# Head of a graph-layer kernel: the first loads over two queues, the attention vector to all partitions by DMA, and the bias scalar from columns

## The chip, the cores and the metric

The kernel runs on one core of one Trainium2 chip. The metric is the device time of one execution in microseconds (us). TensorE (PE) multiplies matrices, VectorE (DVE), ScalarE (ACT) and GpSimd (POOL) work elementwise, SyncE (SP) issues most DMAs; ScalarE can issue DMAs too, from a queue of its own.

## The reference

```
Xw = X @ Wv + bv
sj = Xw @ aw[:d, 0];  si = Xw @ aw[d:, 0]
e = leaky_relu(sj[:, None, :] + si[:, :, None] + ab[0], 0.2)
alpha = A * exp(e)
transition = alpha / (sum(alpha, -1, keepdims=True) + 1e-12)
H = 0;  Xk = X
for k in range(3):
    H = H + Xk @ Wk[k] + bk[k]
    Xk = einsum('bij,bjd->bid', transition, Xk)
out = layernorm(x + relu(H))
```

x is (16, 512, 256), adj (A) is (16, 512, 512), Wv 256x256, aw 512x1, Wk 3x256x256, all f32.

## The kernel before

Sixteen batches go through one software pipeline that is written out by hand, engine by engine, with a semaphore for each step; nothing is scheduled. A batch has four tiles of 128 nodes. Each f32 product is made of three passes in a faster format: operands are split into a high and a low part, and high*high, high*low and low*high are summed (`split_product`, L380 to L382; the 256 inputs are two halves, `dt` 0 and 1, so a tile takes 6 passes and four tiles 24). Wv is never applied: its product with the two halves of aw is folded into two extra columns (SJ, SI) beside W0, so that sj and si come out of the same product as X @ W0.

Per batch PE makes `features_b` (X @ [W0, folded columns], 258 columns, 24 passes), `features_a` (X @ [W2, W1], 512 columns, 24 passes), `hop1` and `hop2` (products with the attention weights). The head, ahead of the loop, is what the change touches. In it every engine has a fixed order:

- SP issues, in this order, x of batch 0 as it lies (`x_res`, four quarters of 32 partitions, 128 KB each), Wv, W0, W2 and W1 (`wv_sb`, `w_raw`, 256 KB each), adj of batch 0 (`a_blk`, four quarters of 256 KB), then x and adj of the batches behind. ACT issues aw, bv and ab, POOL issues bk.
- PE runs zero products (`warm_up`, 6, then 4, then 3) that keep it busy while loads and splits are under way. Between them it spreads aw over the partitions (`spread_aw`, a product with ones), transposes x of batch 0 (`turn_natural`), and sums the bias rows and spreads bv (`sum_bias`). Then it waits on `folded_split` and starts `features_b`, then `spread_si`, `features_a` of batch 0, and `begin_hop1`.
- ACT copies the spread aw out of PSUM, rounds the turned x (`high_x`, L545), W0, the folded columns (L647), copies bv and the bias out, and rounds W2 W1 (L652).
- DVE makes the folded columns by four row dot products (L856; they need Wv and the spread aw), then the low part of x (`low_x`, L701, twice), the low part of the folded columns (L863, which raises `folded_split`), the scalar of the bias by two more dot products (L868), and keeps the four feature tiles (`keep_xw0`, L706). Behind that it transposes adj (`turn_adj`, L695) and multiplies it with the exponentials (`make_alpha`, L728).
- POOL makes the low part of W0 (L1003) and of W2 W1 in one instruction (L1006, which raises `wa_split`).

## Time and profile before

| | |
|---|---|
| median of 3 runs | 345.88 us (345.62 to 346.1) |
| profiled execution, its own time | 346.31 us |
| its span, first to last instruction | 344.5 us |
| mean granted TensorE clock | 0.994 |
| busy PE / DVE / ACT / POOL | 97% / 80% / 75% / 71% |
| DMA over the span | 45.83 MB, mean 133 GB/s |

The profiled execution took 1.8 us more than its span, so what moves the span is compared with 346.31 us, and the difference is then taken from the median of 345.88 us. Positions below are us from the span's start. A matmul row's length includes the drain of the array; where matmuls follow each other the distance between starts, or the row of the chain, is the cost.

### The profile page before, as it was taken

To read this page: it belongs to the slowest core of one execution; us is meant where nothing else is said; L and a number is where in the kernel's file an instruction comes from. 1 tells how busy PE (TensorE), PEld (TensorE's weight loads), DVE (VectorE), ACT (ScalarE), POOL (GpSimd) and SP (SyncE) were. 2 spreads that over 40 slices of the span, in tenths; PEclk is the share of its full clock that TensorE was granted. 3 is DMA by queue.
4 is the path that set the end of the run, shared out by engine and by line. 5 is a ranking of instruction groups with operands and counts; after the bars stand their busy time and mean duration, and the time that the engine had idled before them with its cause. 6 is when DMAs were issued, how large, how long until landed. Compare 5 with 4: busy or idle time off the path is not lost.

```text
span 344.5 us, 6868 instructions
## 1 busy us (share of the span) xinstructions
PE 335.0 (97%) x2351; PEld 311.3 (90%) x2351; DVE 274.4 (80%) x689; ACT 256.9 (75%) x603; POOL 245.2 (71%) x280
## 2 busy tenths in 40 slices
PE   8999999999999999999999999999999999999992
PEld 4879899898999999898999989899998989999992
DVE  1588899597987979798897979889797967877675
ACT  2485948769697896969689696968969695979741
POOL 2426786967779596877959687786959775686822
PEclk9999999999999999999999999999999999999997
DMA  7999935897658488776848767684737573222204
GB/s 199 196 184 186 151 66 136 127 197 124 155 133 145 127 139 192 122 169 136 146 126 146 171 122 185 132 163 118 138 95 124 141 127 100 88 61 67 61 3 122
DMA packets 85162, 45.83 MB, mean 133 GB/s; under 512 B 33411, under 2 KB 83335, under 8 KB 85128
## 3 DMA queue, kind: packets, MB, share of 16 engines
q1 hardware_dynamic: 84628, 45.13, 64.5%
q8 instruction: 18, 0.29, 0.4%
q10 hardware_dynamic: 468, 0.27, 0.2%
q14 instruction: 16, 0.13, 0.2%
q0 software_dynamic: 32, 0.00, 0.0%
HBM read 36.97 MB, written 8.42 MB: 132 GB/s over the span
## 4 chain that ended last, share of the span: by engine, by line
PE 94%; DVE 4%; issue 1%; POOLq 0%; POOL 0%; DVEq 0%
PE feat_ps L380 13%; PE feat_ps L381 13%; PE feat_ps L382 13%; PE hop_ps L434 8%; PE hop_ps L436 8%; PE hop_ps L435 8%; PE hop_ps L451 8%; PE hop_ps L454 8%; PE hop_ps L450 8%; PE feat_ps L476 2%; PE hop_ps L409 1%; DVE h L758 1%; PE si_ps L461 1%; DVE at L695 1%; DVE y L768 1%
## 5 line engine op out<-in xcount | busy, mean ns | idle before, releaser
L929 POOL TENSOR_TENSOR alpha_low<-expo,alpha_high 128x512 fp32r<-128x512 f32 x64 | 85.4, 1358 | 8.6 <-DVE alpha_high L733 8.6
L380 PE MATMUL feat_ps<-w_high,xt_high 128*128 128x512 f32 (+1 forms) x256 | 87.5, 342 | 0.3 <-DVE xw L706 0.2
L381 PE MATMUL feat_ps<-w_low,xt_high 128*128 128x512 f32 (+1 forms) x256 | 87.3, 341 | 0.0
L382 PE MATMUL feat_ps<-w_high,xt_low 128*128 128x512 f32 (+1 forms) x256 | 87.3, 341 | 0.0
L434 PE MATMUL hop_ps<-g_high,alpha_high 128*128 128x258 f32 x256 | 72.7, 284 | 0.4 <-DVE g L745 0.4
L436 PE MATMUL hop_ps<-g_high,alpha_low 128*128 128x258 f32 x256 | 72.4, 283 | 0.0
L435 PE MATMUL hop_ps<-g_low,alpha_high 128*128 128x256 f32 x256 | 72.0, 281 | 0.0
L916 POOL TENSOR_TENSOR g_low<-g,g_high 128x256 fp32r<-128x256 f32 x60 | 51.6, 860 | 28.1 <-ACT g_high L581 28.0
L451 PE MATMUL hop_ps<-g_high,alpha_low 128*128 128x256 f32 x240 | 67.1, 279 | 0.0
L454 PE MATMUL hop_ps<-g_low,alpha_high 128*128 128x256 f32 x240 | 67.1, 279 | 0.0
L450 PE MATMUL hop_ps<-g_high,alpha_high 128*128 128x256 f32 x240 | 67.0, 279 | 0.0
L768 DVE SCALAR_TENSOR_TENSOR y<-h,x_res 128x256 f32<-128x256 f32 x64 | 59.9, 935 | 3.8
L586 ACT ACTIVATE squares<-y,total 128x256 f32<-128x256 f32 x60 | 30.6, 510 | 41.0 <-DVE y L768 39.8
L380 PEld LDWEIGHTS feat_ps<-w_high,xt_high 128*128 128x128 f32 x256 | 48.7, 190 | 6.0 <-issue 0.5
L382 PEld LDWEIGHTS feat_ps<-w_high,xt_low 128*128 128x128 f32 x256 | 48.9, 191 | 5.8
L381 PEld LDWEIGHTS feat_ps<-w_low,xt_high 128*128 128x128 f32 x256 | 48.8, 191 | 5.3
L720 DVE TENSOR_TENSOR g_low<-feat_ps,g_high 128x256 fp32r<-128x256 f32 x64 | 26.5, 417 | 31.9 <-ACT xw L551 30.2
L434 PEld LDWEIGHTS hop_ps<-g_high,alpha_high 128*128 128x128 f32 x256 | 48.4, 189 | 0.6 <-DVE g L745 0.6
L435 PEld LDWEIGHTS hop_ps<-g_low,alpha_high 128*128 128x128 f32 x256 | 48.6, 190 | 0.0
L436 PEld LDWEIGHTS hop_ps<-g_high,alpha_low 128*128 128x128 f32 x256 | 48.4, 189 | 0.0
L451 PEld LDWEIGHTS hop_ps<-g_high,alpha_low 128*128 128x128 f32 x240 | 45.1, 188 | 0.8
L450 PEld LDWEIGHTS hop_ps<-g_high,alpha_high 128*128 128x128 f32 x240 | 45.0, 188 | 0.7
(88 smaller groups left out, 682.6 us busy)
## 6 DMA issues: line engine op xcount, KB each, us to landing
a_blk<-in_adj_dram SPq DMA_DIRECT2D x64, 256.0 KB, 5.3
x_res<-in_x_dram SPq DMA_DIRECT2D x64, 128.0 KB, 2.7
out_dram<-y SPq DMA_DIRECT2D x60, 128.0 KB, 2.9
x_blk<-in_x_dram SPq DMA_DIRECT2D x56, 128.0 KB, 4.3
si_row<-si_nodes SPq DMA_DIRECT2D x13, 256.0 KB, 3.6
w_raw<-in_L_gnn_Wk_dram SPq DMA_DIRECT2D x3, 256.0 KB, 4.2
wv_sb<-in_L_gnn_Wv_dram SPq DMA_DIRECT2D x1, 256.0 KB, 3.7
out_dram<-y SPq DMA_DIRECT2D x4, 64.0 KB, 1.8
```

Source lines behind the costliest of these rows:

```text
L380: pe.matmul(ps, xh, w_high[:, dt, c0:c1], start=(dt == 0), stop=False)
L381: pe.matmul(ps, xh, w_low[:, dt, c0:c1], start=False, stop=False)
L382: mm = pe.matmul(ps, xl, w_high[:, dt, c0:c1], start=False, stop=(dt == DT - 1))
L434: pe.matmul(ps[:, 0:D + 2], ah, g2_high[:, j, :], start=(j == 0), stop=False)
L435: pe.matmul(ps[:, 0:D], ah, g2_low[:, j, :], start=False, stop=False)
L436: mm = pe.matmul(ps[:, 0:D + 2], al, g2_high[:, j, :], start=False, stop=(j == NT - 1))
L450: pe.matmul(ps, ah, g1_high[:, j, :], start=(j == 0), stop=False)
L451: pe.matmul(ps, al, g1_high[:, j, :], start=False, stop=False)
L454: mm = pe.matmul(ps, ah, g1_low[:, j, :], start=False, stop=(j == NT - 1))
L768: dve.scalar_tensor_tensor(out=y[:, b.slot, t, :], in0=h[:, t % 2, :], scalar=0.0, in1=x_res[:, b.slot, t, :], op0=ALU.max, op1=ALU.add, a ...
L916: pool.tensor_tensor(g1_low[:, t, :], g1[:, t, :], g1_high[:, t, :].bitcast(F32), ALU.subtract).then_inc(g1_split, 1)
L929: pool.tensor_tensor(alpha_low[:, n.slot, j, :], expo[:, j, :], alpha_high[:, n.slot, j, :].bitcast(F32), ALU.subtract).then_inc(alpha_spl ...
```

## The change

It edits only the head.

- Loads. SP issues quarters 0 and 1 of x and of adj of batch 0, ACT issues quarters 2 and 3 of both. ACT's order is now: two quarters of x, aw broadcast from DRAM to all 128 partitions (`aw_row`, 256 KB written), bk, aw as columns (`aw_col`, 4 values per partition), bv as columns (`bv_col`, 2 values), ab, the activation table, two quarters of adj, and only then its computing.
- aw. `spread_aw` on PE and the copy out of PSUM on ACT are gone; the row dot products wait for the DMA (`aw_loaded`).
- The bias scalar. bv . (aw_low_half + aw_high_half) was two dot products over 256 elements behind a product with ones; now DVE adds the two columns of aw and multiplies them with bv's columns (2 elements per partition) ahead of the folded dot products, and PE sums over the partitions by a product with ones of one column (`sum_bias_dot`).
- Warm-ups are 6 and 4 in place of 6, 4 and 3.
- DVE's order: the low part of the folded columns stands between the two `low_x`.
- W2 W1: ACT rounds them in two halves, DVE makes the low part of half 0 ahead of `keep_xw0`, POOL that of half 1; PE waits for each half in `split_product`.

```diff
-WARM_UPS = (6, 4, 3)
+WARM_UPS = (6, 4)
...
-            load_res(FIRST)
+            load_res(FIRST, range(NQ // 2))
...
-            load_a(FIRST)
+            load_a(FIRST, range(NQ // 2))
...
-            def spread_aw():
-                pe.wait_ge(bias_ones_made, 1)
-                pe.wait_ge(aw_loaded, 16)
-                pe.matmul(aw_ps, ones[0:1, :], aw_sb[:, :], start=True, stop=True).then_inc(aw_spread, 1)
...
-                pe.matmul(bv_ps, ones[0:1, :], bv_sb[:, :], start=True, stop=True).then_inc(bias_summed, 1)
+            def sum_bias_dot():
+
+                pe.wait_ge(bias_part_made, 1)
+                pe.matmul(bias_dot_ps, ones[:, :], bias_part[:, :], start=True, stop=True).then_inc(bias_dot_made, 1)
...
-            act.dma_start(aw_sb[:, :], aw.rearrange("e o -> o e")).then_inc(aw_loaded, 16)
-            act.dma_start(bv_sb[:, :], bv.rearrange("(o e) -> o e", o=1)).then_inc(bv_loaded, 16)
+            for q in range(NQ // 2, NQ):
+                act.dma_start(x_res[q * Q:(q + 1) * Q, FIRST.slot], res_d[FIRST.at, q]).then_inc(res_loaded[FIRST.slot], 16)
+            act.dma_start(aw_row[:, :, :].rearrange("p m e -> p (m e)"),
+                          aw.rearrange("e o -> (o e)").partition_broadcast(P)).then_inc(aw_loaded, 16)
+            act.dma_start(bk_rows[:, :], bk).then_inc(bk_loaded, 16)
+            act.dma_start(aw_col[:, :, :], aw.rearrange("(h p t) o -> p h (t o)", h=2, t=DT)).then_inc(aw_columns_loaded, 16)
+            act.dma_start(bv_col[:, :], bv.rearrange("(p t) -> p t", t=DT)).then_inc(bv_loaded, 16)
...
+            dve.wait_ge(aw_columns_loaded, 16)
+            dve.tensor_tensor(aw_sum[:, :], aw_col[:, 0, :], aw_col[:, 1, :], ALU.add).then_inc(aw_summed, 1)
+            dve.wait_ge(aw_summed, 1)
+            dve.wait_ge(bv_loaded, 16)
+            dve.tensor_tensor_reduce(column_scratch[:, :], bv_col[:, :], aw_sum[:, :], 1.0, 0.0, ALU.mult, ALU.add,
+                                     bias_part[:, :]).then_inc(bias_part_made, 1)
...
-            dve.wait_ge(aw_kept, 1)
+            dve.wait_ge(aw_loaded, 16)
...
+            dve.wait_ge(wa_high_made, 1)
+            dve.tensor_tensor(w_low[:, 0, 0:WA], w_raw[:, 0, 0:WA], w_high[:, 0, 0:WA].bitcast(F32),
+                              ALU.subtract).then_inc(wa_split[0], 1)
```

On PE, from its first product of the head to the first pass of `features_b` (L380), this stood before (L461 is the spread of aw, L466 and L468 are the bias rows and bv):

```order
L476 MATMUL feat_ps<-warm 128x512 x6
L461 MATMUL si_ps<-aw_sb,ones 128x512
L476 MATMUL feat_ps<-warm 128x512 x4
L409 MATMUL hop_ps<-ident,x_res 128x128 x8
L466 MATMUL hop_ps<-bk_rows,ones 128x256
L468 MATMUL hop_ps<-bv_sb,ones 128x256
L476 MATMUL feat_ps<-warm 128x512 x3
L380 MATMUL feat_ps<-w_high,xt_high 128x258
```

And in the same place of the changed kernel:

```order
L475 MATMUL feat_ps<-warm 128x512 x6
L409 MATMUL hop_ps<-ident,x_res 128x128 x8
L462 MATMUL hop_ps<-bk_rows,ones 128x256
L467 MATMUL si_ps<-bias_part,ones 128x1
L475 MATMUL feat_ps<-warm 128x512 x4
L380 MATMUL feat_ps<-w_high,xt_high 128x258
```

The transposes of x moved up behind the first six warm-ups, and a one-column product that waits for DVE stands ahead of the last four.

On DVE, behind the four folded dot products, this stood before, down to the first transposes of adj (L868, L872 and L875 make the bias scalar):

```order
L701 TENSOR_TENSOR xt_low<-hop_ps,xt_high 128x512 x2
L863 TENSOR_TENSOR w_low<-w_raw,w_high 128x2x2
L868 ISA scratch,dots<-bv_row,aw_row 128x256
L868 ISA dots 128x1
L868 ISA scratch,dots<-bv_row,aw_row 128x256
L868 ISA dots 128x1
L872 TENSOR_TENSOR dots<-dots 128x1
L875 TENSOR_TENSOR bias_row<-dots,ab_col 128x1
L706 TENSOR_TENSOR xw<-feat_ps,bias_row 128x258 x4
L695 STREAM_TRANSPOSE at<-a_blk 128x4x4x32 x2
```

And in the changed kernel, where L870 is the low part of the folded columns and L878 that of half 0 of W2 W1:

```order
L703 TENSOR_TENSOR xt_low<-hop_ps,xt_high 128x512
L870 TENSOR_TENSOR w_low<-w_raw,w_high 128x2x2
L703 TENSOR_TENSOR xt_low<-hop_ps,xt_high 128x512
L875 TENSOR_TENSOR bias_row<-si_ps,ab_col 128x1
L878 TENSOR_TENSOR w_low<-w_raw,w_high 128x512
L708 TENSOR_TENSOR xw<-feat_ps,bias_row 128x258 x4
L697 STREAM_TRANSPOSE at<-a_blk 128x4x4x32 x2
```

The low part of the folded columns, for which PE waits, moved ahead of one `low_x`, the two wide dot products left this place, and a subtraction over 512 elements came in ahead of the kept tiles.

## Rows read from the trace of the kernel before

**Rows 1.** The page: busy us, share of the span, instructions, by engine.
```profile
PE 335.0 (97%) x2351; PEld 311.3 (90%) x2351; DVE 274.4 (80%) x689; ACT 256.9 (75%) x603; POOL 245.2 (71%) x280
```

**Rows 2.** The chain that ended last, head: start us, us, what.
```profile
1.32 2.93 PE feat_ps L476 x6
4.25 2.00 PE si_ps L461 x2
6.25 2.00 PE feat_ps L476 x4
8.26 1.71 PE hop_ps L409 x8
9.96 1.15 PE hop_ps L466 x2
11.11 0.85 PE hop_ps L468 x2
11.97 1.58 PE feat_ps L476 x3
13.54 0.21 PE feat_ps L380
...
15.90 0.12 PE feat_ps L382
...
17.48 0.44 DVE xw L706
```

**Rows 3.** Timeline of DVE, head: start us, us, instruction, [idle before <-releaser].
```profile
7.03 0.43 DVE L856 CUSTOM_DVE_ANT_0 scratch<-wv_sb,aw_row 128x256 f32<-128x256 f32 x1 [6.03 <-ACT aw_row L640]
...
8.79 0.08 DVE L856 DVE_READ_ACCUMULATOR2_ANT w_raw<- 128x1 f32 x1
9.84 1.48 DVE L701 TENSOR_TENSOR xt_low<-hop_ps,xt_high 128x512 fp32r<-128x512 f32 x2 [0.97 <-ACT xt_high L545]
11.32 0.40 DVE L863 TENSOR_TENSOR w_low<-w_raw,w_high 128x4 fp32r<-128x4 f32 x1
...
13.34 0.16 DVE L872 TENSOR_TENSOR dots<-dots 128x1 f32<-128x1 f32 x1
...
17.82 1.29 DVE L695 STREAM_TRANSPOSE at<-a_blk 128x512 f32<-128x512 f32 x2
20.10 0.69 DVE L728 TENSOR_TENSOR expo<-at,expo 128x512 f32<-128x512 f32 x1 [0.99 <-ACT expo L571]
```

**Rows 4.** Timeline of ACT and POOL, the high and low parts of W2 W1.
```profile
12.54 1.06 ACT L652 CAST w_high<-w_raw 128x1024 fp32r<-128x1024 f32 x1
...
13.67 2.38 POOL L1006 TENSOR_TENSOR w_low<-w_raw,w_high 128x1024 fp32r<-128x1024 f32 x1 [1.28 <-ACT w_high L652]
```

**Rows 5.** Timeline of SP's queue: last quarter of x, last W, last quarter of adj.
```profile
2.17 0.43 SPq L297 DMA_DIRECT2D x_res<-in_x_dram  x1
...
4.48 0.61 SPq L337 DMA_DIRECT2D w_raw<-in_L_gnn_Wk_dram  x1
...
6.84 1.29 SPq L293 DMA_DIRECT2D a_blk<-in_adj_dram  x1
```

**Rows 6.** DMA issues of those moments and Wv: KB each, us to landing.
```profile
x_res<-in_x_dram SPq DMA_DIRECT2D x1, 128.0 KB, 3.6
wv_sb<-in_L_gnn_Wv_dram SPq DMA_DIRECT2D x1, 256.0 KB, 3.7
w_raw<-in_L_gnn_Wk_dram SPq DMA_DIRECT2D x1, 256.0 KB, 5.5
a_blk<-in_adj_dram SPq DMA_DIRECT2D x1, 256.0 KB, 8.7
```

**Rows 7.** Windows: from:to us, length, PEclk, share of the DMA engines, GB/s.
```profile
2.00:4.00 2.00, 1.00 0.67 193
4.00:6.00 2.00, 1.00 1.00 274
...
12.00:14.00 2.00, 1.00 1.23 189
```

More of the change, by code:

```diff
@@ L103, in gnn_resnorm @@
         wv_sb = sb("wv_sb", [P, DT, D])
-        aw_sb = sb("aw_sb", [1, 2 * D])
         aw_row = sb("aw_row", [P, 2, D])
-        bv_sb = sb("bv_sb", [1, D])
-        bv_row = sb("bv_row", [P, D])
+        bv_col = sb("bv_col", [P, DT])
+        aw_col = sb("aw_col", [P, 2, DT])
+        aw_sum = sb("aw_sum", [P, DT])
         bk_rows = sb("bk_rows", [HOPS, D])
-        ones = sb("ones", [HOPS, P])
+        ones = sb("ones", [P, P])
         ab_col = sb("ab_col", [P, 1])
         scratch = sb("scratch", [P, D])
-        dots = sb("dots", [P, 4])
+        column_scratch = sb("column_scratch", [P, DT])
+        bias_part = sb("bias_part", [P, 1])
         bias_row = sb("bias_row", [P, WB])
@@ L174, in gnn_resnorm @@
         wa_high_made = sem("wa_high_made")
-        wa_split = sem("wa_split")
+        wa_split = [sem(f"wa_split{dt}") for dt in range(DT)]
         natural_turned = sem("natural_turned")
@@ L289, in load_x, with load_a, load_res @@
                     sp.dma_start(x_blk[q * Q:(q + 1) * Q, n.slot], x_d[n.at, q]).then_inc(x_loaded[n.slot], 16)
-            def load_a(n):
-                for q in range(NQ):
+            def load_a(n, quarters=range(NQ)):
+                for q in quarters:
                     sp.dma_start(a_blk[q * Q:(q + 1) * Q, n.slot], a_d[n.at, q]).then_inc(a_loaded[n.slot], 16)
-            def load_res(n):
-                for q in range(NQ):
+            def load_res(n, quarters=range(NQ)):
+                for q in quarters:
                     sp.dma_start(x_res[q * Q:(q + 1) * Q, n.slot], res_d[n.at, q]).then_inc(res_loaded[n.slot], 16)
@@ L375, in split_product @@
                         pe.wait_ge(xt_split, DT * n.at + dt + 1)
-                        if n == FIRST and c0 == WA:
-                            pe.wait_ge(w0_split, dt + 1)
+                        if n == FIRST:
+                            pe.wait_ge(w0_split if c0 == WA else wa_split[dt], dt + 1 if c0 == WA else 1)
                     xh = xt_high[:, slot3(n), dt, t * P:(t + 1) * P]
@@ L516, in _ @@
             sum_bias()
-            warm_up(WARM_UPS[2])
+            sum_bias_dot()
+            warm_up(WARM_UPS[1])
             pe.wait_ge(folded_split, 1)
@@ L521, in _ @@
             spread_si(FIRST)
-            pe.wait_ge(wa_split, 1)
             for t in range(NT):
@@ L632, in iteration @@
                         deviate(b, t)
-            act.dma_start(aw_sb[:, :], aw.rearrange("e o -> o e")).then_inc(aw_loaded, 16)
-            act.dma_start(bv_sb[:, :], bv.rearrange("(o e) -> o e", o=1)).then_inc(bv_loaded, 16)
+            for q in range(NQ // 2, NQ):
[5 more added lines that the diff above has]
+            act.dma_start(bv_col[:, :], bv.rearrange("(p t) -> p t", t=DT)).then_inc(bv_loaded, 16)
             act.dma_start(ab_col[:, :], ab.partition_broadcast(P)).then_inc(ab_loaded, 16)
             act.preload_act_table(ACT.Exp)
-            act.wait_ge(aw_spread, 1)
-            act.copy(aw_row[:, :, :].rearrange("p m e -> p (m e)"), aw_ps).then_inc(aw_kept, 1)
+            for q in range(NQ // 2, NQ):
+                act.dma_start(a_blk[q * Q:(q + 1) * Q, FIRST.slot], a_d[FIRST.at, q]).then_inc(a_loaded[FIRST.slot], 16)
             high_x(FIRST, 0)
@@ L648, in _ @@
             act.wait_ge(bias_summed, 1)
-            act.copy(bv_row[:, :], bv_ps).then_inc(bv_kept, 1)
             act.copy(bias_row[:, 0:D], bias_ps).then_inc(bias_sum_kept, 1)
             act.wait_ge(wa_loaded, 2 * 16)
-            act.copy(w_high[:, :, 0:WA], w_raw[:, :, 0:WA]).then_inc(wa_high_made, 1)
+            for dt in range(DT):
+                act.copy(w_high[:, dt, 0:WA], w_raw[:, dt, 0:WA]).then_inc(wa_high_made, 1)
             leaky(FIRST, 0)
@@ L860, in _ @@
             low_x(FIRST, 0)
-            low_x(FIRST, 1)
             dve.wait_ge(folded_high_made, 1)
@@ L864, in _ @@
                               ALU.subtract).then_inc(folded_split, 1)
-            dve.wait_ge(bv_kept, 1)
-            for half in range(2):
-                dve.tensor_tensor_reduce(scratch[:, :], bv_row[:, :], aw_row[:, half, :],
-                                         1.0, 0.0, ALU.mult, ALU.add,
-                                         dots[:, half:half + 1]).then_inc(bias_dots_made, 1)
-                dve.wait_ge(bias_dots_made, half + 1)
-            dve.tensor_tensor(dots[:, 2:3], dots[:, 0:1], dots[:, 1:2], ALU.add).then_inc(bias_dots_made, 1)
-            dve.wait_ge(bias_dots_made, 3)
+            low_x(FIRST, 1)
+            dve.wait_ge(bias_dot_made, 1)
             dve.wait_ge(ab_loaded, 16)
-            dve.tensor_tensor(bias_row[:, SJ:SJ + 1], dots[:, 2:3], ab_col[:, :], ALU.add).then_inc(bias_made, 1)
+            dve.tensor_tensor(bias_row[:, SJ:SJ + 1], bias_dot_ps, ab_col[:, :], ALU.add).then_inc(bias_made, 1)
             dve.wait_ge(bias_made, 1)
+            dve.wait_ge(wa_high_made, 1)
+            dve.tensor_tensor(w_low[:, 0, 0:WA], w_raw[:, 0, 0:WA], w_high[:, 0, 0:WA].bitcast(F32),
+                              ALU.subtract).then_inc(wa_split[0], 1)
             dve.wait_ge(bias_sum_kept, 1)
```

25 lines of the change are left out of this document (10 added, 15 removed).

## Prediction

> **What bounds the kernel now.** I read the page first. PE is busy 97% of the span [rows 1], no other engine over 80%, so time is gained only where PE gets to its real work sooner, or stands still less. Next I read the chain that ended last, in order of time. In its head [rows 2] nearly all links are PE, one after another, without a wait: six warm-ups, the spread of aw (2.00 us), four warm-ups (2.00), the transposes of x (1.71), the bias rows (1.15), bv (0.85), three warm-ups (1.58), and only at 13.54 the first pass of features_b. Seven links, 12.2 us, and none of them is a feature product. The reader is to see that the loads and the other engines do not set the 13.54: it is the length of PE's own list.
>
> Then I looked for how far the others were. On DVE [rows 3] the low part of the folded columns, the last thing that features_b's first pass waits for, is finished at 11.32 + 0.40 = 11.72, 1.8 us ahead of 13.54. So shortening PE's list pays at once, but after 1.8 us DVE's list is next. DVE's list is tied to aw: its first dot product waits 6.03 us, until 7.03, for the copy of the spread aw.
>
> The chain shows TensorE's clock too. Passes of 258 columns stand about 0.215 us apart from 13.54 on and 0.12 us apart from 15.90 on [rows 2]: 1.2 GHz, then 2.4 GHz. 24 passes thus took 3.9 us, 11 of them (2.36 us by their distance) at the slow level. The rise came 3.9 us after 11.97, the start of the last stretch in which PE did nothing but full-height products.
>
> Behind that the two engines run side by side: DVE transposes adj at 17.82, ends 1.29 us later and then stands 0.99 us until the exponentials are there at 20.10 [rows 3].
>
> **The change part by part.**
>
> *PE's list.* Gone: spread of aw 2.00, bv 0.85, and three of thirteen warm-ups at about 0.5 each, 1.58. Added: a one-column product, not in the trace; between nothing and the 0.85 of a product of 256 columns with the same kind of operands; I take 0.3, because one column is nearest to nothing but the load of weights and the drain remain. PE's list alone would start features_b at 13.54 - 2.00 - 0.85 - 1.58 + 0.3 = 9.4. It isn't the bound any more, so I work out the rest.
>
> *x.* The last quarter was issued at 2.17 and landed 3.6 later, at 5.8 [rows 5, 6]. With two queues the four issues of 0.43 each take half the time, 0.86 us less, so x lands between 4.9 and 5.8. The transposes need 1.71 behind it and end by 7.5 at the latest, against 9.96 before. That is cover for ACT: rounding x is done before DVE asks for it. This edit in itself is costed at nothing.
>
> *aw, Wv and the columns.* This is the first real term. Wv (issued right behind x, at 2.60) landed 3.7 later, at 6.3. Now x (0.52 MB), Wv (0.26) and the broadcast aw (0.26), 1.05 MB, must come in. The DMA engines moved 193 GB/s from 2 to 4 us and 274 from 4 to 6 [rows 7]: 0.39 MB by 4.0, 0.93 by 6.0, so 1.05 by 6.4. Wv's own bytes, 0.79 MB, were in by 5.5 by the same sum, and its landing was reported 0.8 later. That gives 7.2 for aw; if the earlier issue is turned fully into earlier data, 0.86 less, 6.35. I take the middle, 6.8, and 0.1 more for the columns, which stand behind aw in ACT's queue: 6.9, with ends 6.3 and 7.8.
>
> *DVE's list.* Added ahead of the dot products: an addition of 2 elements (0.16, the row of one element) and a dot product of 2 elements with its read-out (between 0.16 + 0.08 and 0.43 + 0.08 [rows 3]; I take 0.3, near the lower end because 2 elements are nearer to 1 than to 256). So the four dot products start at 6.9 + 0.45 = 7.35 rather than 7.03. They last 8.87 - 7.03 = 1.84, to 9.2. low_x of half 0 is half of 1.48, to 9.95 (before, DVE stood 0.97 us here for ACT's rounded x; x is now earlier, so this wait goes). The low part of the folded columns, 0.40, to 10.35. PE may start at 10.4. The second low_x ends at 11.1; the first three passes of features_b take 0.65, to 11.05, so that costs nothing. W0's low part on POOL would have to be 1 us later than before to matter.
>
> So PE starts features_b at 10.4 in place of 13.54: 3.1 us earlier.
>
> *The clock.* PE's last warm-ups now begin when DVE's small dot product is there, at 7.4 + 0.3, and end near 9.7; then PE stands idle for 0.7 us. The list before had no such hole. So the unbroken stretch starts with features_b itself. With the 3.9 us of the trace the rise comes at 14.3: 18 passes at 0.215 (3.9 us), 6 at 0.12 (0.7 us), end at 15.0, where before it was 17.45. The slow clock takes back 0.7 of the 3.1 us. The two bounds: the rise stays at the instant of before, 15.85, then all 24 passes are slow, end 15.55, gain 1.9; or the warm-ups count in spite of the hole, rise 3.9 after 7.7, at 11.6, then 5 or 6 slow passes, end 13.8, gain 3.6. I take the first, 2.4 us, because its row is the nearest.
>
> *W2 W1.* The last of them landed at 4.48 + 5.5 = 10.0 [rows 5, 6]. Now SP's queue shares the DMA engines with ACT's, so later, up to 12 or so. ACT rounds two halves of 0.53 (half of 1.06), DVE's half is 0.74, POOL's half of 2.38 is 1.2 [rows 4]: 12.0 + 1.06 + 1.2 = 14.3, against about 15.6 at which features_a wants it. Covered. DVE's share stands ahead of the four kept tiles: 12.5 + 0.74 = 13.3, and the last tile is ready for keeping at 15.0 only. If W2 W1 landed after 13.5 this cover is gone and each us counts.
>
> *adj.* Its last quarter landed at 6.84 + 8.7 = 15.5 [rows 5, 6], unseen, since DVE came to it at 17.82 only. With the gain DVE comes at 15.4. The 0.26 MB of the broadcast put in front cost 0.9 us at 280 GB/s and 1.4 at 189 (the rate while adj comes in), less up to 0.86 for earlier issue: landing between 15.5 and 16.9, I take 16.2. DVE's two transposes and the 0.99 us of idle time let it be as late as 20.10 - 1.29 - 2.4 = 16.4 without cost. Covered, by 0.2 us.
>
> Sum: nothing else in the loop is changed, and from 18 us on PE is full, so the head's gain stays. 346.31 - 2.4 = 343.9 for an execution like the profiled one; taken from the median, 345.88 - 2.4 = 343.5.
>
> A rule of the Trainium skill speaks against the two queues. In "DMA: Bandwidth & Descriptors", section "Issuing engines are not separate DMA queues", it says that DMAs from any engine run on the same 16 DMA engines and interleave, so a second issuer saves only issue time. This trace has those engines at a share of 1.00 from 4 to 6 us, so it agrees for that stretch, and at 0.67 from 2 to 4 us, where issue time can still be saved. What this would do is worked out as the second rival.
>
> **The rivals.**
>
> *The clock rises late.* For it: a hole of 0.7 us ahead of features_b, and that in the trace PE was issuing from 1.32 on and still had the slow level at 13.54. Against: the hole is short. Gain 1.9 or a little less, 344.0 to 344.4.
>
> *Shared DMA engines eat the gain.* For it: their share is 1.00 to 1.23 from 4 us on [rows 7], and 0.26 MB more is moved in the head, while ACT's half of adj is now served beside W2 W1 and no longer behind it. Against: 0.67 from 2 to 4 us. If the columns come at 8.5 in place of 6.9, features_b starts at 12.0 and the gain is about 1.0; if adj's last quarter lands at 18.0, DVE is 1.6 us late for the exponentials, and of 2.4 us 0.8 stays. 344.9 to 345.5.
>
> *The clock rises early.* The last four warm-ups and features_b count as one stretch. Gain 3.0 to 3.6, 342.3 to 342.9. For it: ten warm-ups and earlier dense work. Against: 15.85 in the trace, after two other groups of warm-ups that did not bring it.
>
> *Slower.* One mechanism: two quarters of adj are issued by ACT behind seven other issues and the table load, and DVE needs all four quarters. Without any gain the latest harmless landing is 20.10 - 1.29 = 18.8. If they land after 19.5, 4 us later than before, DVE's products of adj and with them hop1 are over 0.7 us later than before: 346.6 and more. Nothing in the rows makes 4 us out of 0.26 MB, so this is unlikely.
>
> **How the numbers follow.** The forecast (DVE's list sets the start, rise about 14.3) 0.50; rise late 0.18; rise early 0.10; shared DMA engines 0.17, of which the half is within 0.7 us of no change; slower 0.05. A measurement of this kernel tells 0.2% (0.7 us) from no change. Faster: 0.50 + 0.18 + 0.10 + 0.08 = 0.86; same 0.09; slower 0.05. The predicted time is 343.5. The range goes from 342.5, most of the early rise, to 345.1, the late rise with columns at 7.8 (gain 1.9 - 0.9 = 1.0) and a part of the DMA case.
>
> **What would show it.** Right: PE's first features_b pass near 10.4 behind an idle time of 0.5 to 1 us whose releaser is DVE's low part of the folded columns; DVE's first dot product at 7.2 to 7.5; passes of 0.215 us until about 14.3; the row of the si spread near 15.5; no idle time ahead of DVE's transposes of adj beyond 1 us. Wrong: a first dot product after 8, a long idle time in front of adj's transposes or in front of the low part of W2 W1, 24 slow passes, or an idle time on PE between 20 and 30 us that was not there.

## The result and the profile after

The changed kernel takes **347.48 us** (median of 15 runs, 346.2 to 348.18), the kernel before on the same chip 345.24 us (15 runs, 343.17 to 347.04). The ratio is 1.006, with a 95% interval of 1.0038 to 1.0082: slower by about 0.6%, where 343.5 us and faster were forecast, and outside the range of 342.5 to 345.1. The profiled execution took 347.05 us (span 345.2).

The page of the changed kernel, the counterpart of [rows 1]: busy us, share of the span, instructions, by engine.

```profile
PE 331.2 (96%) x2346; PEld 309.7 (90%) x2346; DVE 271.9 (79%) x688; ACT 256.1 (74%) x602; POOL 244.2 (71%) x279
```

PE has 3.8 us less to do than before (335.0; the forecast took 4.1 off its list), and the span is 0.7 us longer. So work went and waiting came. The chain that ended last, in its head (the counterpart of [rows 2]: start us, us, what):

```profile
2.75 0.40 ACTq L637
...
3.18 7.80 DMA bv_col<-in_L_gnn_bv_dram
...
11.13 0.12 DVE column_scratch L858
...
11.34 0.42 DVE scratch L864
...
14.02 0.58 PE feat_ps L380
14.61 0.22 PE feat_ps L381
...
16.54 0.21 PE feat_ps L381
16.76 0.13 PE feat_ps L382
...
18.20 0.13 PE feat_ps L382
```

Before, this head was seven links of PE without a wait. Now its longest link is a transfer: the 1 KB of bv's columns, 7.80 us on its way. Behind it stand DVE's two small operations, DVE's four dot products and the folded columns, and features_b begins at 14.02, 0.5 us later than before and 3.6 later than the 10.4 of the forecast. The last pass ends at 18.33, before at 17.45.

DVE's timeline, the counterpart of [rows 3] (start us, us, instruction, idle before and its releaser):

```profile
9.71 0.16 DVE L855 TENSOR_TENSOR aw_sum<-aw_col 128x2 f32<-128x2 f32 x1 [8.71 <-DMA aw_col<-in_L_gnn_aw_dram]
11.13 0.16 DVE L858 CUSTOM_DVE_ANT_0 column_scratch<-bv_col,aw_sum 128x2 f32<-128x2 f32 x1 [1.26 <-DMA bv_col<-in_L_gnn_bv_dram]
...
11.34 0.42 DVE L864 CUSTOM_DVE_ANT_0 scratch<-wv_sb,aw_row 128x256 f32<-128x256 f32 x1
...
13.81 0.15 DVE L870 TENSOR_TENSOR w_low<-w_raw,w_high 128x4 fp32r<-128x4 f32 x1
...
18.70 1.29 DVE L697 STREAM_TRANSPOSE at<-a_blk 128x512 f32<-128x512 f32 x2
20.98 0.69 DVE L730 TENSOR_TENSOR expo<-at,expo 128x512 f32<-128x512 f32 x1 [0.99 <-ACT expo L568]
```

The first dot product shows no idle time of its own. Both its operands were there (Wv at 8.0, the broadcast aw at 8.5, by the rows below), but DVE works in order, and it stood until 11.13 for two columns of numbers that only a bias needs. PE's timeline shows the same hole:

```profile
4.66 1.92 PE L409 MATMUL hop_ps<-ident,x_res 128*128 128x128 f32 x8 [0.42 <-DMA x_res<-in_x_dram]
7.74 0.67 PE L462 MATMUL hop_ps<-bk_rows,ones 3*128 3x256 f32 x2 [1.17 <-DMA bk_rows<-in_L_gnn_bk_dram]
11.36 0.59 PE L467 MATMUL si_ps<-bias_part,ones 128*128 128x1 f32 x2 [2.95 <-DVE bias_part L858]
11.81 2.06 PE L475 MATMUL feat_ps<-warm 128*128 128x512 f32 x4
```

PE got its x early (4.66) and then had nothing to use it for. It stood 1.17 and 2.95 us where before it had no wait. The landings (KB, us from issue to landing; compare [rows 6]) and the issue of two of them:

```profile
1.65 0.42 SPq L334 DMA_DIRECT2D wv_sb<-in_L_gnn_Wv_dram  x1
```
```profile
1.67 0.45 ACTq L634 DMA_DIRECT2D aw_row<-in_L_gnn_aw_dram  x1
```
```profile
wv_sb<-in_L_gnn_Wv_dram SPq DMA_DIRECT2D x1, 256.0 KB, 6.3
aw_row<-in_L_gnn_aw_dram ACTq DMA_DIRECT2D x1, 256.0 KB, 6.8
aw_col<-in_L_gnn_aw_dram ACTq DMA_DIRECT2D x1, 2.0 KB, 6.9
bv_col<-in_L_gnn_bv_dram ACTq DMA_DIRECT2D x1, 1.0 KB, 7.8
```

Wv was issued 1.0 us earlier than before and landed at 8.0, 1.6 us later (before it was issued at 2.65 and took 3.7, so 6.35). The windows, the counterpart of [rows 7] (from:to us, length, PEclk, share of the DMA engines, GB/s):

```profile
2.00:4.00 2.00, 1.00 1.04 292
4.00:6.00 2.00, 1.00 0.85 148
6.00:8.00 2.00, 1.00 1.00 266
8.00:10.00 2.00, 0.95 1.13 256
10.00:12.00 2.00, 0.50 1.19 225
12.00:14.00 2.00, 0.50 1.17 282
14.00:16.00 2.00, 0.50 1.21 258
16.00:18.00 2.00, 0.84 1.15 171
```

From 2 to 4 us the second queue does what one hopes of it (292 GB/s, before 193). From 4 to 6 us the rate is 148 where it was 274. In that stretch the broadcast was under way, while the small loads hardly were: 15 of the 170 packets moved in it were under 512 B. Over both stretches nearly the same bytes came in as before, (292 + 148) x 2 us = 0.88 MB against (193 + 274) x 2 us = 0.93 MB. The PEclk column shows a second thing: granted 1.00 falls to 0.50 near 10 us, after PE had stood idle, and comes back after 16 us. The passes say the same: 0.21 to 0.22 apart until 16.76, then 0.12. The clock had been up before that fall: the bias rows at 7.74 took 0.67 us (0.69 in the execution of the first experiment that is at the higher level, 1.22 at the lower level before).

**Where the difference arises.** One anchor serves for all profiles of this study: PE's first product of alpha (its hop_ps group). Before:

```profile
26.05 0.28 PE L434 MATMUL hop_ps<-g_high,alpha_high 128*128 128x258 f32 x1
```

After:

```profile
26.93 0.28 PE L434 MATMUL hop_ps<-g_high,alpha_high 128*128 128x258 f32 x1
```

From there to the end of the span it is 344.5 - 26.05 = 318.4 us and 345.2 - 26.93 = 318.3 us. In the profiles of the twelve experiments the same difference is 318.2 to 318.5. So what this change does is done before that product. The profiled pair differs by 0.9 us there and by 0.7 us in its time, while the medians differ by 2.2; the first experiment shows where a part of that comes from.

### The profile page after: what moved, and what is told of

Read it like the earlier page. It is cut to its first block, busy times and chain, and to the rows that moved or that the text cites. A ratio compares the mean times of both kernels' runs of the same rounds, so it can differ in the third digit from the quotient of the medians.

```text
span 345.2 us, 6860 instructions
## 1 busy us (share of the span) xinstructions
PE 331.2 (96%) x2346; PEld 309.7 (90%) x2346; DVE 271.9 (79%) x688; ACT 256.1 (74%) x602; POOL 244.2 (71%) x279
## 4 chain that ended last, share of the span: by engine, by line
PE 90%; DVE 5%; DMA 2%; issue 1%; ACTq 1%; POOLq 0%; DVEq 0%; POOL 0%
PE feat_ps L380 13%; PE feat_ps L382 13%; PE feat_ps L381 13%; PE hop_ps L434 8%; PE hop_ps L436 8%; PE hop_ps L435 8%; PE hop_ps L450 8%; PE hop_ps L454 8%; PE hop_ps L451 8%; DMA bv_col<-in_L_gnn_bv_dram 2%; DVE h L760 1%; DVE at L697 1%; DVE y L770 1%; DVE g L747 0%; DVE stats L777 0%
## 5 line engine op out<-in xcount | busy, mean ns | idle before, releaser
L380 PE MATMUL feat_ps<-w_high,xt_high 128*128 128x512 f32 (+1 forms) x256 | 87.5, 342 | 0.4 <-DVE xw L708 0.2
L770 DVE SCALAR_TENSOR_TENSOR y<-h,x_res 128x256 f32<-128x256 f32 x64 | 57.3, 895 | 3.8
L380 PEld LDWEIGHTS feat_ps<-w_high,xt_high 128*128 128x128 f32 x256 | 48.8, 191 | 6.8 <-DVE w_low L870 0.9
```

The costliest lines, as they stand in the source:

```text
L380: pe.matmul(ps, xh, w_high[:, dt, c0:c1], start=(dt == 0), stop=False)
L770: dve.scalar_tensor_tensor(out=y[:, b.slot, t, :], in0=h[:, t % 2, :], scalar=0.0, in1=x_res[:, b.slot, t, :], op0=ALU.max, op1=ALU.add, a ...
```

## The experiments

The main account is that the loads are late: the small ones stand on ACT's queue behind bulk ones, share the DMA engines with SP's queue, and DVE and PE meet them in order. The rivals are TensorE's clock (the holes on PE keep it slow), the broadcast against the spread by PE, and adj on ACT's queue. All medians are of 12 runs (11 for the tenth) against 32 to 35 runs of the kernel before on the same chip. Those medians of before were 345.75, 345.82 and 345.27 in the three batches (experiments 1 to 4, 5 to 8, 9 to 12), each on another chip. Each timeline below is that of one execution.

**1. The kernel before once more**, without an edit, for a second profile of it.

> The kernel before, unchanged, with a profile and the clock of every run. The profiled pair differs by 0.7 us (347.05 against 346.31), the medians by 2.2 us (347.48 against 345.24). Theory A (the head's clock varies from run to run in the kernel before, since its head has no hole on TensorE, and its profiled run was one of the late ones): times spread over 2 us or more, and a profile of a fast run shows the passes of features_b at 0.12 us apart earlier than 15.9 us, or from the start. Theory B (noise of the chip outside the head): the head of this profile is as before within 0.2 us, whatever the run's time. Ratio to the kernel before 1.000 in either case.

345.09 us (343.12 to 347.15), ratio 0.9976 (0.9949 to 1.0003): the same kernel, as it must be. The range is what matters: 4 us wide. Its profiled execution took 343.97 us, 2.3 us less than the profile on which the prediction was built. PE's timeline in it:

```profile
4.18 1.23 PE L461 MATMUL si_ps<-aw_sb,ones 1*128 1x512 f32 x2
5.34 1.20 PE L476 MATMUL feat_ps<-warm 128*128 128x512 f32 x4
6.38 1.11 PE L409 MATMUL hop_ps<-ident,x_res 128*128 128x128 f32 x8
...
10.00 0.39 PE L380 MATMUL feat_ps<-w_high,xt_high 128*128 128x258 f32 x1 [0.56 <-DVE w_low L863]
```

The same four warm-ups took 2.00 us in [rows 2] and 1.20 here; in this execution TensorE was at its higher level from about 5 us on. Then PE's list ends at 9.4, PE waits 0.56 us for DVE, and features_b starts at 10.00 and not at 13.54. A new wait stands behind it, for adj:

```profile
16.57 1.30 DVE L695 STREAM_TRANSPOSE at<-a_blk 128x512 f32<-128x512 f32 x2 [2.94 <-DMA a_blk<-in_adj_dram]
```

So in such an execution adj's landing near 16.5, and not the start of features_b, sets how early the alpha product can come. It comes at 23.70, 2.35 us ahead of the first profile, and the span is 2.4 us shorter. So the kernel before has a head that is sometimes PE's list and sometimes DVE's and the loads'. The runs of the changed kernel are spread over 2 us, all of them above 346. The 2.4 us that were to be won are in part won by the kernel before in such executions. How often they come, two profiles don't tell.

**2. The columns first on ACT's queue**: the small loads ahead of x and the broadcast.

```diff
+            act.dma_start(aw_col[:, :, :], aw.rearrange("(h p t) o -> p h (t o)", h=2, t=DT)).then_inc(aw_columns_loaded, 16)
+            act.dma_start(bv_col[:, :], bv.rearrange("(p t) -> p t", t=DT)).then_inc(bv_loaded, 16)
             for q in range(NQ // 2, NQ):
...
             act.dma_start(bk_rows[:, :], bk).then_inc(bk_loaded, 16)
-            act.dma_start(aw_col[:, :, :], aw.rearrange("(h p t) o -> p h (t o)", h=2, t=DT)).then_inc(aw_columns_loaded, 16)
-            act.dma_start(bv_col[:, :], bv.rearrange("(p t) -> p t", t=DT)).then_inc(bv_loaded, 16)
```

> The changed kernel, with one move: ACT issues the columns of aw and bv ahead of its quarters of x, not behind the broadcast aw. Theory A (the columns' place in the queue behind the broadcast holds DVE's list): the columns land by 4 us, DVE's first dot product starts at about 8.6 (when the broadcast aw is there) in place of 11.34, features_b near 11.3 in place of 14.0, 1.5 to 2.7 us faster than the changed kernel. Theory B (it is the broadcast, or full DMA engines, and not the order): aw lands a further 1 us later because x does, the first dot product starts at 10 or later, under 1 us faster than the changed kernel.

346.02 us (345.09 to 347.13), ratio 1.0015 (0.999 to 1.004), 1.5 us less than the changed kernel by the medians; the intervals overlap by 0.0002. The columns were there at 4.4, and DVE then waited for the next thing:

```profile
9.21 0.43 DVE L864 CUSTOM_DVE_ANT_0 scratch<-wv_sb,aw_row 128x256 f32<-128x256 f32 x1 [4.64 <-DMA aw_row<-in_L_gnn_aw_dram]
```

The late columns had cost 2.1 us of the first dot product (11.34 to 9.21; 8.6 was expected); the broadcast, still 6.3 us under way, is the rest. x paid for it: its quarters on ACT's queue landed 4.4 after issue (3.1), and PE waited for them until 7.09.

**3. One queue**: x and adj back on SP, everything else of the change kept.

```diff
-            load_res(FIRST, range(NQ // 2))
+            load_res(FIRST)
...
-            load_a(FIRST, range(NQ // 2))
+            load_a(FIRST)
...
-            for q in range(NQ // 2, NQ):
-                act.dma_start(x_res[q * Q:(q + 1) * Q, FIRST.slot], res_d[FIRST.at, q]).then_inc(res_loaded[FIRST.slot], 16)
...
-            for q in range(NQ // 2, NQ):
-                act.dma_start(a_blk[q * Q:(q + 1) * Q, FIRST.slot], a_d[FIRST.at, q]).then_inc(a_loaded[FIRST.slot], 16)
```

> The changed kernel with x and adj of batch 0 issued by SP alone again, all else as changed. Theory A (the broadcast and the columns behind it are the cost, the two queues are not): the broadcast starts 0.9 us earlier and shares with x; DVE's first dot product between 9 and 11.5, time within 1 us of the changed kernel. Theory B (the two queues are the cost, since Wv is served beside ACT's loads): Wv lands 3.7 us after its issue again, at 6.3, the columns by 8, and features_b before 11.5, 2 us or more faster than the changed kernel.

344.77 us (344.2 to 345.63), ratio 0.9978 (0.9955 to 1.0001). Against the changed kernel's 1.006 (1.0038 to 1.0082) the intervals lie apart: the two queues for x and adj cost 0.8%, about 2.8 us, in this kernel, where x stands ahead of aw and the columns. That is the second theory's size (2 us or more). DVE's timeline:

```profile
6.96 0.16 DVE L854 CUSTOM_DVE_ANT_0 column_scratch<-bv_col,aw_sum 128x2 f32<-128x2 f32 x1 [0.57 <-DMA bv_col<-in_L_gnn_bv_dram]
...
7.54 0.43 DVE L860 CUSTOM_DVE_ANT_0 scratch<-wv_sb,aw_row 128x256 f32<-128x256 f32 x1 [0.40 <-DMA wv_sb<-in_L_gnn_Wv_dram]
```

The dot products start 3.8 us earlier, at 7.54. In place of it PE stands 2.52 us for x, and features_b starts at 12.09 (before 11.5 was expected). Wv took 4.9 us and not 3.7, with the broadcast beside it (4.1 in the eighth experiment, without it).

**4. aw spread by PE, in the changed kernel**: 2 KB of aw in one row, spread and copied as before; the columns right behind it, x after them.

```diff
+            spread_aw()
...
+            act.dma_start(aw_sb[:, :], aw.rearrange("e o -> o e")).then_inc(aw_loaded, 16)
+            act.dma_start(aw_col[:, :, :], aw.rearrange("(h p t) o -> p h (t o)", h=2, t=DT)).then_inc(aw_columns_loaded, 16)
+            act.dma_start(bv_col[:, :], bv.rearrange("(p t) -> p t", t=DT)).then_inc(bv_loaded, 16)
             for q in range(NQ // 2, NQ):
...
-            act.dma_start(aw_row[:, :, :].rearrange("p m e -> p (m e)"),
-                          aw.rearrange("e o -> (o e)").partition_broadcast(P)).then_inc(aw_loaded, 16)
```

> The changed kernel with the columns issued first, as in the kernel with that one move, and also aw loaded to one partition (2 KB) and spread by PE as in the kernel before, so nothing is broadcast by DMA. Theory A (the broadcast is a cost of its own: 128 reads of the same 2 KB, which took 140 to 550 ns each in the trace of the changed kernel against 100 to 140 for those of Wv beside them): Wv lands by 6 us in place of 8.0, DVE's first dot product starts at 7.2, set by ACT's copy behind its DMA issues, features_b at 11.6 or earlier (PE's list is then 2.0 us longer), and it is 1 us or more faster than the kernel with only the columns moved. Theory B (the broadcast costs no more than its bytes): Wv lands as late as in the kernel with only the columns moved, within 0.5 us, and the two times are within 0.5 us.

345.78 us (345.06 to 346.65), ratio 1.0003 (0.9982 to 1.0025). The first dot product is back at 7.01, and Wv lands 4.0 after issue (6.3 with the broadcast). But now the small loads stand ahead of x on ACT's queue: x's quarters there took 4.6, PE waited 1.79 us for them, until 8.03, and features_b started at 13.36. The time is 0.2 us below that of the second experiment, where 1 us or more was expected, so without the broadcast this kernel gains nothing over it by the times. Its profiled execution (346.65 us) was the slowest of the twelve. In these two experiments what stood behind the first loads on ACT's queue, here x, was late.

**5. The two queues alone, in the kernel before.**

```diff
-            load_res(FIRST)
+            load_res(FIRST, range(NQ // 2))
...
-            load_a(FIRST)
+            load_a(FIRST, range(NQ // 2))
...
+            for q in range(NQ // 2, NQ):
+                act.dma_start(x_res[q * Q:(q + 1) * Q, FIRST.slot], res_d[FIRST.at, q]).then_inc(res_loaded[FIRST.slot], 16)
```

(and the same for a_blk, behind the table load)

> The kernel before with one part of the change: ACT issues quarters 2 and 3 of x ahead of its small loads and those of adj behind the table load. No broadcast, no columns. Theory A (the two queues take turns at every DMA engine, so Wv, W0 and adj on SP's queue get half the turns while ACT's queue has packets, and this is a cost with or without the broadcast): Wv is issued at 1.65 and lands at 5.5 or later, no earlier than 3.7 us after its issue, the small loads of ACT land later than before; the time is 0 to 1 us slower than the kernel before, or no faster. Theory B (what costs is the broadcast beside the two queues): x lands by 5.0, Wv by 5.4, and the kernel is 0.5 to 1 us faster than before.

346.13 us (344.1 to 346.66), ratio 1.0017 (0.9989 to 1.0044): no gain, perhaps a small loss. Wv and the window in which it should have come in:

```profile
wv_sb<-in_L_gnn_Wv_dram SPq DMA_DIRECT2D x1, 256.0 KB, 6.1
```
```profile
4.00:6.00 2.00, 1.00 0.52 132
```

Wv takes 6.1 us without any broadcast (3.7 before), and the engines are busy only half of the time. So it is not for want of room for the bytes that Wv is late, and the first theory holds. Why the engines stood half idle is not shown here; the twelfth experiment tries one cause.

**6. The changed kernel with its hole filled**: eight warm-ups between the bias rows and the small product.

```diff
-WARM_UPS = (6, 4)
+WARM_UPS = (7, 8, 4)
...
-            sum_bias_dot()
             warm_up(WARM_UPS[1])
+            sum_bias_dot()
+            warm_up(WARM_UPS[2])
```

> The changed kernel with warm-ups of 7, 8 and 4 in place of 6 and 4, the 8 between the bias rows and the one-column product, where TensorE stands idle for 3 us. They fill idle time only. Theory A (the holes cost the clock, and the clock is about half of the 2.2 us by which the medians differ): the clock is at its upper level when features_b starts at 14.0, its 24 passes take 2.9 us and not 4.3, and the kernel is 1.0 to 1.5 us faster than the changed one, 346.0 to 346.5. Theory B (the clock would rise late in any case, or DVE's list and adj are the bound behind it): within 0.4 us of the changed kernel, 347.1 to 347.9.

346.56 us (345.75 to 347.56), ratio 1.0039 (1.0011 to 1.0066). The clock came up, but late: granted 0.50 from 9 to 15 us, and behind the first pass all passes of features_b stand 0.12 apart. The eight filling products ran at the lower level (3.78 us) and past the data: the small product ran at 12.89, 0.9 us after its data, so features_b started at 15.03, and the alpha product came at 26.76, 0.2 us earlier than in the changed kernel. By the medians 0.9 us is won, of the 1.0 to 1.5 that were expected. The interval overlaps that of the changed kernel, so this run alone doesn't settle the size.

**7. One queue, its hole filled.** The third experiment with twelve warm-ups in the first group.

```diff
-WARM_UPS = (6, 4)
+WARM_UPS = (12, 4)
```

> The changed kernel with x and adj issued by SP alone, and with 12 warm-ups in place of 6 ahead of the transposes, where TensorE waits 2.5 us for x (6 more at 0.49 us are 2.9 us, at the upper level 1.5). Theory A (with that hole filled the clock rises before features_b): features_b starts at 10.8 to 11.5 (the four last warm-ups are shorter) in place of 12.1 and runs at 0.12 us a pass; adj's landing near 16 then bounds, and the time is 1 to 1.5 us below the same kernel with the hole, 343.3 to 343.8, below the kernel before too. Theory B (the hole is no cause): the rise stays near 13.5, the 0.4 us by which the warm-ups overrun delay PE, 344.8 to 345.3.

**343.75 us** (343.02 to 344.53), ratio 0.9955 (0.993 to 0.9979), the lowest median of these kernels, 1.0 us below the third. The two ran on different chips and the intervals of their ratios overlap, but seven of the twelve runs lie below the fastest run of the third (344.2). The wait for x shrinks from 2.52 to 0.85, and features_b starts 1.3 us earlier:

```profile
10.76 0.39 PE L380 MATMUL feat_ps<-w_high,xt_high 128*128 128x258 f32 x1 [0.92 <-DVE w_low L866]
```

The transposes of x took 1.20 instead of 1.95. But in this execution (344.45 us, one of the other five) the clock did not stay up: the passes of features_b stand 0.21 to 0.22 apart from 11.74 to 14.54, and the alpha product comes at 24.26 where it came at 24.30 in the third. So the times speak for a gain from the work added to PE, and the profile doesn't show it; that the clock makes it is not shown.

**8. One queue, aw by PE, columns behind it.** No broadcast.

```diff
-WARM_UPS = (6, 4)
+WARM_UPS = (6, 2)
...
+            act.dma_start(aw_sb[:, :], aw.rearrange("e o -> o e")).then_inc(aw_loaded, 16)
             act.dma_start(aw_col[:, :, :], aw.rearrange("(h p t) o -> p h (t o)", h=2, t=DT)).then_inc(aw_columns_loaded, 16)
             act.dma_start(bv_col[:, :], bv.rearrange("(p t) -> p t", t=DT)).then_inc(bv_loaded, 16)
+            act.dma_start(bk_rows[:, :], bk).then_inc(bk_loaded, 16)
             act.dma_start(ab_col[:, :], ab.partition_broadcast(P)).then_inc(ab_loaded, 16)
```

> x and adj issued by SP alone, aw loaded to one partition (2 KB) and spread by TensorE as before, the columns issued by ACT behind it, warm-ups 6 and 2, the rest as changed. No broadcast and no second queue for large loads. Theory A (broadcast and second queue are the two costs, the rest of the change is good): Wv lands 3.7 us after its issue, at 6.3, the first dot product starts by 7.0, features_b at 10.3 to 11.0, and it is 0.5 to 2 us faster than the kernel before, 343.8 to 345.2, whatever the clock does. Theory B (the spread on TensorE costs what the broadcast costs): no faster than one queue with the broadcast, 344.8 or more.

343.93 us (343.16 to 344.85), ratio 0.9961 (0.9938 to 0.9984). The columns are used at 4.86, the dot products start at 7.00, and PE has no hole at all:

```profile
4.17 2.07 PE L465 MATMUL si_ps<-aw_sb,ones 1*128 1x512 f32 x2
6.17 1.98 PE L413 MATMUL hop_ps<-ident,x_res 128*128 128x128 f32 x8
8.08 1.22 PE L471 MATMUL hop_ps<-bk_rows,ones 3*128 3x256 f32 x2
9.23 0.59 PE L477 MATMUL si_ps<-bias_part,ones 128*128 128x1 f32 x2
9.68 1.20 PE L485 MATMUL feat_ps<-warm 128*128 128x512 f32 x2
```

features_b starts at 10.68, near the 10.4 forecast for the change. The bias scalar from columns, a shorter warm-up list and the split of W2 W1's low part are thus together worth 0.4% once the columns arrive in time; no run takes them one by one.

**9. The broadcast alone, in the kernel before**: no spread on PE, no copy on ACT.

```diff
-            spread_aw()
...
-            act.dma_start(aw_sb[:, :], aw.rearrange("e o -> o e")).then_inc(aw_loaded, 16)
+            act.dma_start(aw_row[:, :, :].rearrange("p m e -> p (m e)"),
+                          aw.rearrange("e o -> (o e)").partition_broadcast(P)).then_inc(aw_loaded, 16)
```

> The kernel before with one part of the change: aw goes to all partitions by ACT's queue, first in it; TensorE's spread and ACT's copy are gone, warm-ups 6, 4, 3, bias scalar by rows as before. TensorE's list is 2.0 us shorter. Theory A (the broadcast delays Wv by about 1.2 us and x by 0.9 us, as the kernel with one queue shows against those without a broadcast, and this eats half of what TensorE's list gains): Wv lands near 7.5, the first dot product starts at 7.6, features_b at 12.0 or so, and the kernel is 0.5 to 1.5 us faster than before. Theory B (the broadcast is a net loss): DVE's list sets the start at 13 or later, no faster than before.

344.18 us (343.36 to 345.26), ratio 0.9966 (0.9938 to 0.9994): 0.3% faster. Wv landed 5.0 after issue (3.7 before), the first dot product started at 7.64 (7.03), x was waited for until 7.04, and still features_b began at 11.22 because PE's list had lost 2 us. Here the broadcast delays Wv by about 1.3 us and is worth it, standing first on its queue with x on the other.

**10. The changed kernel with adj on SP alone.** x stays on two queues.

```diff
-            load_a(FIRST, range(NQ // 2))
+            load_a(FIRST)
...
-            for q in range(NQ // 2, NQ):
-                act.dma_start(a_blk[q * Q:(q + 1) * Q, FIRST.slot], a_d[FIRST.at, q]).then_inc(a_loaded[FIRST.slot], 16)
```

> The changed kernel with adj of batch 0 issued by SP alone, x still by both. Theory A (what holds Wv and the columns is what stands beside and ahead of them, x's quarters and the broadcast on ACT's queue; adj on ACT's queue comes behind and costs them nothing): Wv lands at 8 and the columns of bv near 11 again, and the time is within 0.5 us of the changed kernel (347.5). Theory B (adj's quarters on ACT's queue take turns from W0, W2 and W1, and this is a part of the loss): 1 us or more faster than the changed kernel.

347.19 us (346.68 to 349.12), ratio 1.0078 (1.0048 to 1.0108): as slow as the changed kernel. DVE:

```profile
10.77 0.16 DVE L856 CUSTOM_DVE_ANT_0 column_scratch<-bv_col,aw_sum 128x2 f32<-128x2 f32 x1 [1.54 <-DMA bv_col<-in_L_gnn_bv_dram]
```

The columns are nearly as late without adj (10.77, against 11.13). From 4 to 6 us the engines moved 221 GB/s here, not 148, and yet Wv took 6.2 us and bv's columns 7.4. Between this kernel and the third stands only the half of x on ACT's queue, and between their ratios 1.0%, with intervals that lie apart.

**11. A candidate: Wv ahead of x on SP, columns then broadcast on ACT, fourteen warm-ups.**

```diff
-            load_res(FIRST, range(NQ // 2))
             sp.dma_start(wv_sb[:, :, :], wv_d).then_inc(wv_loaded, 16)
+            load_res(FIRST)
...
-WARM_UPS = (6, 4)
+WARM_UPS = (14, 4)
```

> A candidate: all large loads on SP, with Wv issued ahead of x; on ACT the columns, then the broadcast aw; 14 and 4 warm-ups, which fill the wait for x. Wv should land by 5.5, the columns by 4, so DVE's first dot product starts at 5.5 to 6.0; x lands near 7.6, features_b starts at 9.8 to 10.5. Theory A (the head's start is the bound): 343.0 to 343.6. Theory B (adj, which lands near 16, bounds the head from there on, as in the profile of the unchanged kernel in which the clock rose early, where DVE waited 2.9 us for it): no faster than the kernel with one queue and filled warm-ups, 343.5 to 344.0, with DVE waiting for adj.

347.0 us (344.05 to 347.7), ratio 1.0048 (1.0018 to 1.0079). It is slower, where 344.0 at most was expected. Wv was there 3.3 us after its issue, but now the broadcast took 6.3 and x 5.0: DVE waited for aw_row until 8.22 and PE for x until 8.76. Later DVE waited 0.93 us for adj, until 16.73, so in this execution adj was the bound again. The profiled execution was the fastest of the twelve (344.05), so its profile doesn't show what its median is made of, and that stays open.

**12. The eighth with ab's load later**: its 128 elements of 4 bytes behind ACT's copy of aw.

```diff
-            act.dma_start(ab_col[:, :], ab.partition_broadcast(P)).then_inc(ab_loaded, 16)
             act.preload_act_table(ACT.Exp)
...
             act.copy(aw_row[:, :, :].rearrange("p m e -> p (m e)"), aw_ps).then_inc(aw_kept, 1)
+            act.dma_start(ab_col[:, :], ab.partition_broadcast(P)).then_inc(ab_loaded, 16)
```

> The kernel with one queue for large loads and aw spread by TensorE, with one move: the load of ab (one f32 to 128 partitions, 128 packets of 4 bytes) is issued behind ACT's copy of aw, at about 6.9, not at 2.6. In the traces the DMA engines' traffic falls while such packets of 4 or 8 bytes are being moved (132 GB/s at a share of 0.52 from 4 to 6 us in the kernel with only the two queues, 183 GB/s at 0.68 in the one that this one is made from). Theory A (the tiny packets hold the engines): the dip goes from 4 to 6 us, x and Wv land 0.5 us or more earlier, and the dip turns up at 8 to 10 us. Theory B (the dip has another cause, as the change from x's packets to Wv's): the dip stays at 4 to 6. The time is within 0.7 us of 343.9 either way, since TensorE's own list bounds that head.

344.43 us (344.01 to 344.71), ratio 0.9991 (0.9966 to 1.0016). The windows of the eighth, and then of this one:

```profile
4.00:6.00 2.00, 1.00 0.68 183
```
```profile
4.00:6.00 2.00, 1.00 1.00 297
...
8.00:10.00 2.00, 1.00 1.18 167
```

With half a kilobyte taken out of the stretch it is 297 GB/s in place of 183, and Wv lands 3.3 after its issue, not 4.1. The dip did not move with the load as expected: from 8 to 10 us 167 GB/s came in where the eighth had 191, at about the same share (1.18 against 1.21). It gains nothing (344.43 against 343.93), because dot products wait for ACT's copy of aw either way (7.00), and ab, 7.1 us under way from 6.28, now stops DVE's bias addition for 2.98 us, until 13.49, and the kept tiles behind it.

## Why the prediction was wrong

**PE's list, its shortening and the next bound.** As forecast: PE lost the spread, the bv product and three warm-ups, and DVE's list, not PE's, set the start of features_b. The one-column product took 0.45 us to the next start (0.3 in the forecast). x came earlier (4.66 on PE).

**The step that failed: "6.9, with ends 6.3 and 7.8" for aw, Wv and the columns.** Measured were 8.0 (Wv), 8.5 (aw), 9.6 (aw's columns) and 11.0 (bv's). The step added the bytes up to a load's last one, divided them by the rate of [rows 7], and gave the columns "0.1 more". The bytes came in nearly as forecast: 0.88 MB from 2 to 6 us where it had 0.93. Two other things were wrong in it. It took the 1.05 MB of x, Wv and aw to come in first. But by 8.0 us the engines had moved 1.45 MB (19, 292, 148 and 266 GB/s for 2 us each), so at least 0.4 MB of loads issued later had come in while aw was not yet complete. And the 3 KB of columns were priced by their bytes, while they stood behind x and aw on ACT's queue and took 6.9 and 7.8 us. The first dot product thus began at 11.34, not at 7.35: 4.0 us late, 1.2 of them up to the landing of aw at 8.5 and 2.8 for the columns that stand ahead in DVE's list. From there on the forecast was 0.35 too high for DVE (2.7 us to features_b, not 3.05) and 0.3 too high for the passes (4.3 us, not 4.6): end of features_b at 15.0 + 4.0 - 0.35 - 0.3 = 18.35, measured 18.33. Experiments 2, 3 and 10 show the cause: small loads first, x back on one queue, adj back alone. No run moves DVE's two small operations behind its dot products; by the rows above this could have taken up to those 2.8 us off DVE's list, an estimate.

**A margin read wrongly, without effect here.** The prediction says that W0's low part on POOL would have to come 1 us later than before to matter. In the trace of the kernel before it was made until 12.4, which is after the 10.4 of the forecast:

```profile
10.97 1.41 POOL L1003 TENSOR_TENSOR w_low<-w_raw,w_high 128x256 fp32r<-128x256 f32 x2 [7.97 <-ACT w_high L645]
```

In the changed kernel it began at 9.87 and was done at 11.3, ahead of 14.02. In experiment 5 PE did wait 0.35 us for it.

**The rival that named the cause** was the second, shared DMA engines, at 0.17. It took the columns at 8.5 where they came at 11.0, and put the other half of its loss on adj, which had none: DVE's transposes of adj at 18.70 have no wait, and experiment 10 finds adj without effect. So it still ended at 344.9 to 345.5. The rule cited beside it, that a second issuing engine saves only issue time (the Trainium skill, "DMA: Bandwidth & Descriptors", "Issuing engines are not separate DMA queues"), should have weighed more: x did come 1.2 us earlier, and Wv 1.6 us later. The same page says in "Queues, rings and completion order" that each DMA engine takes turns between the queues it has work for. The traces agree in so far as Wv on SP's queue suffers from what is on ACT's (3.3 us against 4.1 in experiment 12, 6.1 against 3.7 in experiment 5).

**The clock.** The prediction had one rise, 3.9 us after the start of features_b, which would be 17.9 if counted from 14.02. In the trace the clock was up by 7.74 (above), fell just before 10 us, in the 2.95 us in which PE stood for the late columns, and rose again at 16.76, 2.7 us after the start of features_b. So the wait for the columns came with the lower level for the last warm-ups and the first 11 passes. What the prediction didn't have is that 15.85 in the kernel before is the value of one execution; experiment 1 has it near 5. Against a median of before that contains such executions, a head bound by loads loses more than the 0.9 us that the profiled pair shows at its first alpha product. How much of the remaining 1.3 us this is, no run separates. Filling PE's waits gained 1.0 us by the medians in one queue (experiment 7) and 0.9 in the changed kernel (experiment 6), but neither profile has its alpha product more than 0.2 us earlier.

**Covered, as forecast.** adj (above); the exponentials still set the 0.99 us ahead of DVE at 20.98; nothing behind the first alpha product moved.

**Slower** was priced at 0.05 through adj on ACT's queue. It came through the columns.

## What to carry to other kernels

In this head a load's price was its place in the queue and on the engine that takes it, not its bytes: 1 KB took 7.8 us behind 512 KB and 3.0 us ahead of them. Put the few kilobytes that head a chain first in their queue, and let no bulk transfer in ahead of them. On an engine that works in order don't put the operation that waits for them ahead of one whose data is there. Profile a kernel more than once before subtracting from its timeline: here two executions of the same code start their first real product at 13.54 and at 10.00. Most of this change is good without the second queue for x and adj: the broadcast alone gains 0.3%, and one queue with the hole filled 0.45% (343.75 us). What turns it into a loss is half of x on the second queue, ahead of aw and the columns (1.0% between experiments 10 and 3). With the columns ahead of x (experiment 2) the two queues leave no clear difference from the kernel before, and alone they gain nothing either (experiment 5).

## What the runs showed of the hardware

A load of 4 byte elements on one queue can go with a dip of the bulk traffic of the other that is far beyond its size. With ab's 0.5 KB in the stretch from 4 to 6 us the DMA engines moved 183 GB/s, without it 297 (experiments 8 and 12, one profile each). It is no rule: in experiment 3 ab and both columns were under way in that stretch, 455 packets on ACT's queue, and 241 GB/s came in. The loads of columns and of ab themselves took 2.6 to 8.7 us from issue to landing: in the changed kernel 7.8 for 1 KB.

The granted clock of the head differs from run to run of one program. A record of 1.00 ahead of its first change doesn't say that the higher level was granted: in the first windows of the changed kernel it reads 1.00 while the eight transposes of x take 1.92 us, which take 1.11 in experiment 1. Durations of equal products tell the level.

An addition of one element per partition on DVE took 2.22 us in experiment 9 while POOL worked on 1024 elements per partition, where such an operation takes 0.16 in [rows 3]. DVE's row, and then POOL's:

```profile
11.72 2.22 DVE L866 TENSOR_TENSOR dots<-dots 128x1 f32<-128x1 f32 x1
```
```profile
11.55 2.37 POOL L1000 TENSOR_TENSOR w_low<-w_raw,w_high 128x1024 fp32r<-128x1024 f32 x1 [0.80 <-ACT w_high L646]
```

One such coincidence is no proof of contention, but the addition ends 0.02 us after the subtraction.
